# A two-layer network on eight cores: the outputs of a recurrence as matrix products, sums over head offsets on TensorE, and another order of the calls

## The diff under test

Head attention: GpSimd's parts (its share of the products and of the weighted sum) go to VectorE; the probabilities are divided by their sum before they weight the values; the sum over the 16 head offsets becomes a chain of 16 matmuls with the identity for each tile, which also leaves it transposed. Recurrence: h_kv is no longer built. The states h_kk come from a 32x32 matmul for each batch and head, in place of a 128x128 one for each head with a block-diagonal operand written by ScalarE. The outputs are computed as (key . solution) for each pair of steps, times the decay between them, times the values: 128 small matmuls of keys with solutions for each chunk, a multiply on VectorE, and 128 small matmuls with the values. The calls are interleaved anew: the first chunk's recurrence stands among units 22 to 36 of layer 0, 3 units in place of 10 stand beside the attention of layer 0, and the second chunk's outputs stand after unit 46 (its sums over rows stood after units 40 and 41).

```diff
@@ TensorE: the mix, the states, the products with the queries, the outputs
+        def k_mix(c, n, which):
+            pe.wait_ge(*k_dve[c].done(f"ap{n}{which}"))
+            if n == 0 and which == 0:
+                pe.wait_ge(*k_act[c].done("x2T"))
+            for o in range(which * H1 // 2, (which + 1) * H1 // 2):
+                at = (n * H1 + o) * D
+                last = nc.tensor.matmul(tile_(M_BANK[c][0], n), weighted[:, at:at + D], ident[:], start=(o == 0), stop=(o == H1 - 1))
+            last.then_inc(k_pe[c](f"mix{n}{which}"), 1)
...
-        def m_states(c, n):
+        def m_states(c, n, which):
+            state = STATES[2 * n + which]
+            for h in range(HALF_H):
+                for b in range(GB):
+                    rows_, head = slice(b * N, (b + 1) * N), which * HALF_H + h
+                    last = nc.tensor.matmul(state[rows_, h, 0:KK], span[c][rows_, n, head, :], U_[c][rows_, n, :, head], start=True, stop=True)
+            last.then_inc(m_pe[c](f"st{n}{which}"), 1)
...
-            for h in range(H1):
-                last = nc.tensor.matmul(STATES[n][:, h, 0:KK + D1 * D1], blocks[:, n, h].rearrange("p b n -> p (b n)"), U_[:, n, h, :],
-                                        start=True, stop=True)
...
+        def m_key_query(c):
+            pe.wait_ge(*m_act[c].done("qT"))
+            pe.wait_ge(*m_act[c].done("kT"))
+            for g in range(H1 // HG):
+                for n in tiles:
+                    if g:
+                        pe.wait_ge(*m_pe[c].done(f"kq{n}{g - 1}"))
+                    rows_ = slice(g * N, (g + 1) * N)
+                    for own in range(HG):
+                        h = g * HG + own
+                        for b in range(GB):
+                            tokens = slice(n * P + b * N, n * P + (b + 1) * N)
+                            last = nc.tensor.matmul(OUT_BANKS[c][1 + n][b * N:(b + 1) * N, h * N:(h + 1) * N],
+                                                    keys[c][rows_, own, tokens], query_T[c][rows_, tokens], start=True, stop=True)
+                    last.then_inc(m_pe[c](f"kq{n}{g}"), 1)
+        def m_outputs(c, n):
+            pe.wait_ge(*m_dve[c].done(f"kq{n}"))
+            for b in range(GB):
+                rows_ = slice(b * N, (b + 1) * N)
+                for h in range(H1):
+                    part = slice(n * D + h * D1, n * D + (h + 1) * D1)
+                    last = nc.tensor.matmul(OUT_BANKS[c][0][rows_, part], pairs[c][rows_, n, h, :], value[c][rows_, part],
+                                            start=True, stop=True)
+            last.then_inc(m_pe[c](f"o{n}"), 1)
...
@@ ScalarE: block-diagonal spans out, masked keys in
-            for b in range(GB):
-                last = copy(blocks[:, n, :, b, :], span[c][:, n], scale=in_batch[:, b:b + 1])
...
+            for own in range(HG):
+                last = copy(keys[c][:, own, :], KT_BANK, scale=in_head[:, own:own + 1])
...
@@ GpSimd: its parts of the head products, the weighted sums and the outputs out
-        def k_products(c):
-            pool.wait_ge(*k_act[c].done("kxdup"))
-            tt(prod[:, OFF * D:2 * OFF * D].rearrange("p (o h d) -> p o h d", h=H1, d=D1),
-               kx[c][:, 1, 0, :].rearrange("p (h d) -> p h d", d=D1).unsqueeze(1).broadcast_to([P, OFF, H1, D1]),
-               head_windows(c, 1, 0, OFF), ALU.mult).then_inc(k_pool[c]("prod1"), 1)
-        def k_weighted(c):
-            pool.wait_ge(*k_act[c].done("exp1"))
-            tt(prod[:, (H1 + HO) * D:2 * H1 * D].rearrange("p (o h d) -> p o h d", h=H1, d=D1),
-               sf[c][:, 1, HO:, :].unsqueeze(3).broadcast_to([P, H1 - HO, H1, D1]), head_windows(c, 1, HO, H1),
-               ALU.mult).then_inc(k_pool[c]("hp"), 1)
-            pool.wait_ge(*k_pool[c].done("hp"))
-            mine = prod[:, (H1 + HO) * D:2 * H1 * D].rearrange("p (i x) -> p i x", i=2)
-            tt(mine[:, 0], mine[:, 0], mine[:, 1], ALU.add).then_inc(k_pool[c]("hf"), 1)
...
-        def m_outputs(c):
-            pool.wait_ge(*m_dve[c].done(f"bx1{NC - 1}"))
-            pool.wait_ge(*m_act[c].done(f"hv{NC - 1}"))
-            pool.wait_ge(*m_pool[c].done(f"la{LOW - 1}"))
-            tt(A[c][:, OWN:, 0:D1, :], A[c][:, OWN:, D1, :].unsqueeze(2).broadcast_to([P, D1 - OWN, D1, SYS]),
-               Hv[c].rearrange("p (i j) n h -> p i j (n h)", i=D1)[:, OWN:], ALU.mult).then_inc(m_pool[c]("op"), 1)
...
@@ VectorE
+        def k_probs(c, n):
+            dve.wait_ge(*k_dve[c].done(f"rsum{n}"))
+            tt(sf[c][:, n], sf[c][:, n], rsh[c][:, n].unsqueeze(1).broadcast_to([P, H1, H1]), ALU.mult).then_inc(k_dve[c](f"pn{n}"), 1)
+        def k_weighted(c, n, which):
+            if which == 0:
+                dve.wait_ge(*k_dve[c].done(f"pn{n}"))
+            if c and n == 0 and which == 0:
+                dve.wait_ge(*k_pe[0].done("mix11"))
+            lo, hi = which * H1 // 2, (which + 1) * H1 // 2
+            tt(weighted[:, (n * H1 + lo) * D:(n * H1 + hi) * D].rearrange("p (o h d) -> p o h d", h=H1, d=D1),
                sf[c][:, n, lo:hi, :].unsqueeze(3).broadcast_to([P, hi - lo, H1, D1]), head_windows(c, n, lo, hi),
                ALU.mult).then_inc(k_dve[c](f"ap{n}{which}"), 1)
-        def k_mix(c, n, which):
-            if which == 0:
-                dve.wait_ge(*k_dve[c].done("ap10" if n else "ap01"))
-            if n:
-                dve.wait_ge(*k_pool[c].done("hf"))
-            part = slice(which * D // 2, (which + 1) * D // 2)
-            offsets = (H1 + HO) // 2 if n else H1
-            red(tile_(mixed[c], n)[:, part], prod[:, n * H1 * D:(n * H1 + offsets) * D].rearrange("p (o x) -> p x o", o=offsets)[:, part, :],
-                AX, ALU.add).then_inc(k_dve[c](f"av{n}{which}"), 1)
...
-        def m_outputs(c):
-            dve.wait_ge(*m_dve[c].done(f"bx1{NC - 1}"))
-            dve.wait_ge(*m_act[c].done(f"hv{NC - 1}"))
-            tt(A[c][:, 0:OWN, 0:D1, :], A[c][:, 0:OWN, D1, :].unsqueeze(2).broadcast_to([P, OWN, D1, SYS]),
-               Hv[c].rearrange("p (i j) n h -> p i j (n h)", i=D1)[:, 0:OWN], ALU.mult).then_inc(m_dve[c]("oprod"), 1)
...
+        def m_decayed(c, n):
+            dve.wait_ge(*m_pe[c].done(f"kq{n}{H1 // HG - 1}"))
+            tt(pairs[c][:, n].rearrange("p h n -> p (h n)"), OUT_BANKS[c][1 + n], span[c][:, n].rearrange("p h n -> p (h n)"),
+               ALU.mult).then_inc(m_dve[c](f"kq{n}"), 1)
...
-            red(o1[c].rearrange("p (s j) -> p j s", j=D1)[:, :, systems], A[c][:, :, 0:D1, systems].rearrange("p i j s -> p j s i"),
-                AX, ALU.add).then_inc(S(f"o1{n}"), 1)
...
```

More of the change, by code:

```diff
@@ L734, in mixing_phase @@
     m4, s8, ex8, p8, rank = (sb(k, [P, 2, CHUNKS, NC] + ([EXPERTS] if k != "m4" else [])) for k in "m4 s8 ex8 p8 rank".split())
-    ge = sb("ge", [P, NC, EXPERTS * EXPERTS])
+    ge = each_sb("ge", [P, NC, EXPERTS * EXPERTS])
     x2T = each_sb("x2T", [P, CH])
-    xk, kx0, y2T, mixed = (each(arena, [P, CH]) for _ in range(4))
+    xk, kx0, y2T = (each(arena, [P, CH]) for _ in range(3))
     kx = each(arena, [P, NC, 2, D])
@@ L754, in mixing_phase @@
     gate = each(arena, [P, CH])
-    U_ = arena([P, NC, H1, KK + D1 * D1])
+    U_ = each(arena, [P, NC, KK, H1])
     fm = arena([P, NC, H1, N])
@@ L799, in mixing_phase @@
     g_dve = steps("g_dve", "fb0 fb span0 span1")
[L802 to L806, removed]
+    m_dve = steps("m_dve", "ss aq " + ROOT("q") + " k bk Uk0 Uk1 diag " + ELIM + " rhs " + BACK
+                  + " kq0 kq1 og ss2 ao " + ROOT("o") + " ogn")
+    m_pool = steps("m_pool", "fm0 fm1 q " + " ".join(f"lt{k} la{k}" for k in range(LOW)))
+    s_pe = steps("s_pe", "early ogT x3T t z base znT r1")
     s_act = steps("s_act", "sq ogT x3T t zsq res zn znT e1")
@@ L902, in unit_up @@
                 if c == 0:
-                    pe.wait_ge(*m_act[-1].done(f"hv{NC - 1}"))
+                    pe.wait_ge(*s_dve[0].done("raw"))
+                    pe.wait_ge(*s_act[0].done("res"))
             if u >= RING:
@@ L926, in unit_down @@
                     pe.wait_ge(*f_dve[0].done("sub0"))
+                if u == FIRST[CHUNKS]:
+                    pe.wait_ge(*k_dve[1].done("y1"))
             weights = w2[:, e, which, :] if mixture < CHUNKS else w_dn[:, e, which, :]
@@ L1030, in k_oT @@
[L1030 to L1040, removed]
-        def m_project(c):
[L1044 to L1053, removed]
+                pe.wait_ge(*f_dve[1].done("sub0"))
@@ L1060, in m_gate_rank @@
-            nc.tensor.matmul(G_BANK[c][0:D1, :], g1[:], y2T[c], start=True, stop=True).then_inc(m_pe[c]("g"), 1)
+            pe.wait_ge(*m_act[c].done("v"))
+            nc.tensor.matmul(G_BANK[0:D1, :], g1[:], y2T[c], start=True, stop=True).then_inc(m_pe[c]("g"), 1)
         def m_gate(c):
             pe.wait_ge(*m_act[c].done("gT"))
-            by_tile(G_BANK[c], gT[c], g2[:]).then_inc(m_pe[c]("gate"), 1)
+            by_tile(G_BANK, gT[c], g2[:]).then_inc(m_pe[c]("gate"), 1)
         def m_forgets(c, n):
@@ L1101, in m_states @@
```

(261 more changed lines are left out.)

640 lines of the change are left out of this document (275 added, 365 removed).

## The computation

```python
# layer 1, for each token: attention among its own 16 heads of 8 components
scores = jnp.einsum('bnhd,bnjd->bnhj', q, k) / math.sqrt(D)
A = jax.nn.softmax(scores, axis=-1)
out = jnp.einsum('bnhj,bnjd->bnhd', A, v)
...
# then a recurrence over the 32 steps of a batch, for each of 16 heads (dh = 8)
h_kk = fexp * h_kk + jnp.einsum('bhi,bhj->bhij', bkt, kt)
h_kv = fexp * h_kv + jnp.einsum('bhi,bhj->bhij', bkt, vt)
A = h_kk + diag_lamb
qs = cg_solve(A, qt, CG_ITERS)
ot = jnp.einsum('bhi,bhij->bhj', qs, h_kv)
...
# each layer ends with experts: 8 of 256 hidden columns, in layer 0 a shared one too
h = u * jax.nn.silu(gate)
```

## Where the time went without the edit

| | |
|---|---|
| time, median of 3 runs | 342.33 us (339.74 to 342.7) |
| span of the profiled execution, slowest core (core 4) | 338.1 us |
| the other seven cores | 332.8 to 337.3 us |
| TensorE (PE) busy | 227.2 us, 67% |
| VectorE (DVE) busy | 227.3 us, 67% |
| ScalarE (ACT) busy | 127.6 us, 38% |
| GpSimd (POOL) busy | 107.4 us, 32% |
| chain that ended last | PE 35%, DVE 32%, issue 19%, ACT 6%, POOL 4% |
| matmuls of the 32 expert units of layer 1 (three lines) | 21.7, 21.2 and 20.9 us busy |
| GpSimd's part of the outputs (L1606), a piece of the chain | 3.07 us, at 244.16 and at 282.27 us |
| sum over rows for the outputs (L2048) after it, on the chain | 1.88 and 1.85 us, at 249.12 and 287.65 us |

### Its profile

How to read it: one execution, slowest core, us unless ns; L and a number is a source line. 1 busy time by engine, 2 the same in 40 slices (tenths; PEclk the granted TensorE clock), 3 DMA queues, 4 the chain that set the end, 5 groups by cost and what they waited for, 6 DMA issues and landing times.

```text
span 338.1 us, 5321 instructions; the slowest of 8 cores (332.8 to 338.1 us)
## 1 busy us (share of the span) xinstructions
PE 227.2 (67%) x1491; PEld 175.6 (52%) x1491; DVE 227.3 (67%) x499; ACT 127.6 (38%) x274; POOL 107.4 (32%) x107
## 2 busy tenths in 40 slices
PE   1559879988999876865953700280823777899894
PEld 1223546666789745753823700050811655688794
DVE  0118798895854437698389799999979768813431
ACT  1101343444744843631543550033432232236643
POOL 4013331323111123190239171374123604103123
PEclk9999979999999979599895965576785559599999
DMA  7999910000000003000000000000000000000000
GB/s 178 300 333 253 319 39 2 10 1 4 2 0 2 0 1 61 0 0 2 0 2 0 2 0 0 0 1 1 3 0 0 0 1 0 4 0 2 16 1 17
DMA packets 7673, 13.15 MB, mean 39 GB/s; under 512 B 4071, under 2 KB 6413, under 8 KB 6877
## 3 DMA queue, kind: packets, MB, share of 16 engines
q1 hardware_dynamic: 7645, 12.82, 12.9%
HBM read 12.31 MB, written 0.51 MB: 38 GB/s over the span
## 4 chain that ended last, share of the span: by engine, by line
PE 35%; DVE 32%; issue 19%; ACT 6%; POOL 4%; DMA 1%; DVEq 1%; POOLq 0%; ACTq 0%; SPq 0%
PE ps L913 7%; PE ps L914 6%; PE ps L929 6%; PE ps L230 5%; DVE shared L1848 3%; DVE shared L1925 3%; DVE shared L1992 3%; ACT L1252 2%; DVE shared L458 2%; DVE shared L452 2%; DVE p_hid L1663 2%; DVE shared L1811 2%; DVE shared L511 1%; ACT p_sil L1252 1%; DMA shared<-start 1%
## 5 line engine op out<-in xcount | busy, mean ns | idle before, releaser
L1663 DVE TENSOR_TENSOR p_hid<-p_sil,ps 128x256 f32<-128x256 f32 x68 | 27.8, 417 | 48.8 <-ACT p_sil L1252 48.7
L1252 ACT ACTIVATE p_sil<-ps 128x256 f32<-128x256 f32 x68 | 25.4, 384 | 48.5 <-PE ps L914 46.2
L929 PE MATMUL ps<-w_w,p_hid 128*128 128x128 f32 x144 | 24.1, 294 | 11.6 <-DVE p_hid L1663 10.4
L929 PEld LDWEIGHTS ps<-w_w,p_hid 128*128 128x128 f32 x144 | 22.0, 204 | 17.6 <-issue 16.0
L1102 PE MATMUL ps<-shared,w_w 128*128 128x112 f32 x128 | 18.2, 311 | 18.8 <-DVE shared L1933 9.6
L1102 PEld LDWEIGHTS ps<-shared,w_w 128*128 128x128 f32 x128 | 17.7, 226 | 19.9 <-issue 19.9
L1532 POOL TENSOR_TENSOR p_acc<-p_acc,p_scaled 128x256 f32<-128x256 f32 x16 | 12.6, 787 | 44.0 <-ACT p_scaled L1252 43.6
L230 PE MATMUL ps<-shared 128*128 128x512 f32 x48 | 25.3, 660 | 1.0 <-ACT shared L358 0.8
L929 PE MATMUL ps<-w_w_dn,p_hid 128*128 128x128 f32 x128 | 20.9, 289 | 5.4 <-DVE p_hid L1663 5.4
L929 PEld LDWEIGHTS ps<-w_w_dn,p_hid 128*128 128x128 f32 x128 | 19.6, 201 | 9.2 <-issue 7.6
L952 PE MATMUL ps<-w_ident,shared 128*128 128x128 f32 x12 | 3.2, 361 | 30.9 <-DVE shared L1866 24.7
(11 more groups left out here) (241 smaller groups left out, 536.8 us busy)
## 6 DMA issues: line engine op xcount, KB each, us to landing
w_w<-w SPq DMA_DIRECT2D x1, 2304.0 KB
w_w_up<-w_up SPq DMA_DIRECT2D x1, 2048.0 KB
shared<-w_qkv SPq DMA_DIRECT2D x1, 1536.0 KB, 8.9
late<-early_rows SPq DMA_DIRECT2D x1, 1183.0 KB, 12.2
w_w<-w SPq DMA_DIRECT2D x1, 1152.0 KB
w_w_dn<-w_dn SPq DMA_DIRECT2D x1, 1024.0 KB
shared<-w_out SPq DMA_DIRECT2D x1, 512.0 KB, 10.9
shared<-start SPq DMA_DIRECT2D x1, 353.0 KB, 4.2
```

Source lines behind the costliest of these rows:

```text
L929: last = nc.tensor.matmul(tile_(DOWN_BANKS[u // 2 % 2], n), tile_(hid[:, u % RING, :], n), weights, start=(which == 0 and n == 0), stop=(w ...
L1252: return nc.scalar.activation(out_, in_, func, **kw)
L1663: tt(hid[:, u % RING, :], sil[:, u % RING, :], UP_BANK[u % RING][:, CH:2 * CH], ALU.mult).then_inc(mul, 1)
```

## Measured

Slower: a run takes 2.6% more time than it did.

The changed kernel takes 348.72 us (median of four runs, 347.77 to 349.64) against 342.51 us for the kernel before beside it. The ratio is 1.0265, with a 95% interval of 1.0223 to 1.0307: it is 2.65% slower. The ratio leaves out executions in which one die ran slower at a lower granted clock, so it is larger than the quotient of the two medians and corresponds to 339.74 us for the kernel before.

A forecast was written before the change was run, and what follows sets the result against it. VectorE was taken to bound the kernel until about 288 us, then TensorE with the remaining expert units. Savings of 5 + 6 + 10 us, less 8 to 10 us at the outputs, gave about 11 us less: 331 us, 80% range 317 to 346.

The forecast's parts named there:

- VectorE sets the pace up to about 288 us, so its saved work comes off the path: From about 125 us to the second chunk's outputs near 288 us, VectorE was taken to set the pace.
- GpSimd's removed waits, 6 us: On the chain, two GpSimd waits of 3.07 us go, counted as 6 us less.
- Net 5 us less on VectorE: VectorE loses sums, output products and value products, takes over GpSimd's passes and multiplies: net only 5 us less.
- About 45 us of small matmuls on TensorE: About 1,540 small records on TensorE at 17 to 53 ns each, 26 to 82 us, taken as 45 us.
- 15 us for keys, queries and outputs where 7 us stood, 8 to 10 us more on the path: Second chunk, between solution and gate: 512 records, 9 to 27 us, say 15, on the path where 7 us stood.
- 10 us less tail from the new order: About 5 more expert units done before the second gate, at 2.0 us each: 10 us less tail.
- The strongest way to the other side: Small matmuls at 53 ns or more in TensorE's queue add 30 us, 15 on the path: 346 us; slower by over 1%: 0.18.

## Looking back

### Why the prediction was wrong

The prediction was 331 us, 11 us faster, with a range of 317 to 346 us. The kernel took 348.72 us, 2.65% slower than the one before.

**The main cause.** The outputs of the recurrence are 128 matmuls of 32x32 with 8 columns for each chunk, in an order in which 16 successive ones use the same rows and columns of the array. They take 49 ns a record, 12.48 us a chunk, and both chunks' runs stand whole on the chain that ended last. With the loop turned, the four batches inside the heads, so that successive ones use different tiles of the array, the same matmuls were busy for 8.0 us instead of 25.0 us, and the kernel was at 0.9999 of the one before (0.9973 to 1.0024). Turned for the second chunk alone it was at 1.0160. The order of that loop accounts for the whole loss against the kernel before; the gain of 11 us that was predicted is missing even without it, and the steps below say where. The runs show what the order costs, 49 ns a record against 16 ns, both at a granted clock of 0.50; that it is the weight load that has to wait is read into this and not shown by a record of its own. The Trainium skill, "TensorE: Matmul & The Clock Gate", section "The mechanism", says that a weight load overlaps matmuls in flight only when its row group differs. The turned loop agrees with that for its case (16 ns for 49 ns), but the products of keys and solutions ran at 14 ns a record with the same row group in 32 successive matmuls and only the column group changing, so a change of column tile was enough here.

**VectorE sets the pace up to about 288 us, so its saved work comes off the path.** This is the step that failed. It fits the kernel before from 200 to 260 us, where VectorE is busy 56 of 60 us, and no longer the kernel after. VectorE's saved work, 5 us, and GpSimd's removed waits, 6 us, were counted as 11 us off the path. VectorE in fact lost 31.5 us of work, and on core 2 the second chunk's solution was ready 2.7 us later than before. With the outputs' loop turned it was ready 4.4 us earlier than before, and still the kernel took the same time as the one before. VectorE now waits. Between 220 and 260 us on core 2 it is busy 5.99 + 11.38 = 17.4 of 40 us; before it was 19.31 + 17.31 = 36.6. The windows of core 2, with TensorE first and VectorE third; the kernel before, then the changed kernel:

```profile
220.00:240.00 20.00, 9.56 (x39) 7.07 (x38) 19.31 (x45) 6.89 (x15) 9.16 (x9) 0.67 0.00 1
240.00:260.00 20.00, 8.24 (x56) 6.56 (x55) 17.31 (x54) 6.57 (x9) 6.05 (x5) 0.76 0.00 1
...
200.00:220.00 20.00, 13.33 (x421) 12.49 (x423) 18.33 (x43) 5.41 (x13) 0.00 (x0) 0.50 0.01 3
220.00:240.00 20.00, 18.04 (x188) 16.82 (x186) 5.99 (x20) 2.40 (x8) 1.10 (x2) 0.77 0.01 2
240.00:260.00 20.00, 15.81 (x313) 12.13 (x314) 11.38 (x29) 8.23 (x25) 3.86 (x5) 0.83 0.01 2
```

Before, the end of the second chunk's head attention lay between the steps of the first chunk's elimination, at 218.2 us. In the new order it comes after the first chunk's solution and ends at 235.8 us, 229.2 us with the loop turned. From there to the second elimination runs a chain of short steps from engine to engine, about 20 us, with little else for VectorE to do. So the second elimination begins at 249.7 us even with the loop turned, where it began at 250.8 us before. That the freed time went there is read from the traces; no run moved these calls back, so this cause stays argued.

**Net 5 us less on VectorE.** Mis-sized: 31.5 us. I priced the passes taken over from GpSimd at 2868 and 2741 ns, durations that held GpSimd's work beside them. With GpSimd idle they take 1222 and 1353 ns. Building the key products of the states also became cheaper, in all 13.1 us before and 4.4 us after (1694 ns for 128x256 before and 419 ns after); there the layout was changed too, and no run tells the two apart.

**About 45 us of small matmuls on TensorE.** The total came right, 25.0 + 11.9 + 7.2 = 44.1 us, but by luck: one mean price of 29 ns a record stood for three kinds that took 49, 23 and 14 ns. The sums over head offsets, 19.3 us, were left out of the sum for TensorE altogether, and both chunks' stand on the chain of the changed kernel, 9.75 and 9.54 us. Put back on VectorE they made the kernel about 2.5% slower still.

**15 us for keys, queries and outputs where 7 us stood, 8 to 10 us more on the path.** The place was right and the path was mis-sized: from the second solution to the gate the changed kernel takes 20.6 us, before 7.9 us, 12.6 us more. The small matmuls on it took 2.64 + 0.34 + 12.48 = 15.5 us, as forecast, again because a price too low for the outputs and one too high for the keys cancel. The other 5.1 us had no term: transposes and copies ahead of the matmuls, a pause of 1.63 us between them, the multiply by the decays of 0.70 us. That the same run in the first chunk would delay the second chunk's head attention through TensorE's queue was not priced at all. With that run turned too, 1.6 of the 2.65 points come back on top of the second chunk's 1.0.

**10 us less tail from the new order.** Half of it came: from the second gate to the end the kernel takes 43.0 us instead of 48.4 us. After the gate, on core 2, 24 expert units have their last matmuls to come instead of 27, so 3 more were done before it and not 5.

**The strongest way to the other side.** The prediction named small matmuls at 53 ns or more in TensorE's one queue, 30 us of added work with 15 us of it on the path, and 346 us. The time is near that, and the queue and the path are right. The added work did not come: only the outputs cost 49 ns, and the total stayed at 44.1 us.

### What to carry to other kernels

When small matmuls fill an array tile by tile, try the index that moves the tile in the innermost loop (here 49 ns a record became 16 ns), and price each kind from a row whose successive ones move the tile in the same way. Work moved off a busy engine is worth only the time in which something waits for it: look for what will stand in the receiving engine's queue ahead of the next call that others need. A duration measured beside a busy GpSimd is not the price of the same VectorE pass alone.

### What the runs showed of the hardware

**Runs of small matmuls come in bursts.** In the second chunk's outputs of the kernel with the loop turned, 128 records of matmuls and as many of weight loads, 256 instructions, pass in about 1.9 us at a granted clock of 0.50, and then TensorE pauses for about 2.1 us. The DMA view of core 2 of that kernel from 282 to 294 us shows only this (first in 40 slices of 0.3 us):

```profile
GB/s 0 0 0 0 0 0 0 0 0 0 0 55 0 0 0 0 0 0 0 0 0 0 0 0 55 0 0 0 0 0 0 0 0 0 0 0 0 0 55 0
DMA packets 3, 0.05 MB, mean 4 GB/s; under 512 B 0, under 2 KB 0, under 8 KB 0
q8 instruction: 3, 0.05, 1.8%
```

These are three packets of 16 to 17 KB on the queue for instructions, 64 to 67 bytes for each of 256 instructions. They come at about 285.4, 289.3 and 293.5 us, 3.9 and 4.2 us apart; the bursts begin at 284.54, 288.10 and 292.08 us. At 49 ns a record, 128 records last 6.2 us, more than that spacing, and no pause shows. That the pause is the wait for such a packet is inferred from this agreement; it was not tested by itself.

**VectorE's passes over two operands in SBUF and GpSimd's take turns for whole instructions.** In the kernel before, on core 4, GpSimd's product pass (128x1152) ran from 129.86 to 132.43 us. VectorE's own, started at 130.50 us, ended at 133.64 us, that is 1.2 us after GpSimd's. With GpSimd's pass put back into the changed kernel the one that began later waited, GpSimd in the first chunk (3.74 us in place of 2.55 us) and VectorE in the second (2.60 us for 0.28 us of work). The Trainium skill, "SBUF — State Buffer", section "SBUF: two separate sides", calls the port pair that GpSimd and such passes of VectorE share an exclusive lock: the engine that starts first holds it for the whole instruction, and the other is blocked. These times agree.
